# Attention context matmuls in visits of three and four key tiles, six shared places for probability tiles, and a fixed split of the sum's adds

## What was changed

The context matmuls are no longer done for one tile in each step: steps 4, 7 and 10 do three tiles each and step 1 of the next pass does the last four. All probability tiles, the short last one too, go round six places. GpSimd adds the tiles 1 to 9 and VectorE 10 to 12 (before, GpSimd 4 or 5 of the 12, alternating). The 32 chunks are spread alike in every pass, three or four a step in steps 1 to 10, one or two of them between the halves of the scores and after them, the rest behind the context matmuls. The last tile's context matmul and its add use the 65 rows that exist.

```diff
-RING = 4
-LAG = 2
+RING = 6
+
+PV_AT = {1: ((-1, 9), (-1, 10), (-1, 11), (-1, 12)), 4: ((0, 0), (0, 1), (0, 2)), 7: ((0, 3), (0, 4), (0, 5)), 10: ((0, 6), (0, 7), (0, 8))}
+SUM_AT = 2
...
-CHUNK_PLAN = (
-    ((0, 0, 1), (1, 0, 1), (1, 1, 0), (1, 0, 0), (1, 0, 0), (1, 0, 1), (1, 0, 0), (1, 1, 0), (1, 0, 1), (1, 0, 1)),
...
+CHUNK_PLAN = {1: (0, 0, 2), 2: (1, 1, 1), 3: (1, 1, 1), 4: (1, 1, 2), 5: (1, 1, 1), 6: (1, 1, 1), 7: (1, 1, 2), 8: (1, 1, 1), 9: (1, 1, 1), 10: (1, 1, 2)}
...
-POOL_ADDS = ((2, 4, 5, 8, 10), (2, 4, 5, 8, 10), (2, 5, 8, 10), (2, 4, 6, 8, 10))
+POOL_ADDS = range(1, 10)
...
-        probs = sb("probs", [P, RING + 2, 2 * QC])
+        probs = sb("probs", [P, RING, 2 * QC])
...
-        def slot(q, t):
-            return t % RING if t < NK - 1 else RING + q % 2
+        def slot(b, q, t):
+            return ((b * NQ + q) * NK + t) % RING
...
+                g = (b * NQ + q) * NK + t
+                if g >= RING:
+                    gq, gt = divmod(g - RING, NK)
+                    act.wait_ge(pv_done, at(pv_done, 0, g - RING + 1))
+                    if gt <= N_POOL:
+                        act.wait_ge(add_pool, at(add_pool, 0, gq * N_POOL + max(gt, 1)))
+                    else:
+                        act.wait_ge(add_dve, at(add_dve, 0, gq * N_DVE + gt - N_POOL))
...
-                score_tile(b, bp, q, t)
-                if has_next:
-                    for c in pieces[0]:
-                        chunk(nb, nbp, nq, c)
-                if t >= LAG:
-                    context(b, bp, q, t - LAG)
-                elif has_prev:
-                    context(pb_, pbp, pq, NK - LAG + t)
-                if t == LAG and has_prev:
+                for s in range(2):
+                    score_half(b, bp, q, t, s)
+                    if has_next:
+                        for c in pieces[s]:
+                            chunk(nb, nbp, nq, c)
+                for back, tile in PV_AT.get(t, ()):
+                    if back == 0:
+                        context(b, bp, q, tile)
+                    elif has_prev:
+                        context(pb_, pbp, pq, tile)
+                if t == SUM_AT and has_prev:
                     total(pb_, pq)
                 if has_next:
-                    for c in pieces[1]:
+                    for c in pieces[2]:
                         chunk(nb, nbp, nq, c)
```

More of the change, by code:

```diff
@@ L57 @@
 CH_AT = (0, 400, 800, L - CH)
-RING = 4
-LAG = 2
+RING = 6
+PV_AT = {1: ((-1, 9), (-1, 10), (-1, 11), (-1, 12)), 4: ((0, 0), (0, 1), (0, 2)), 7: ((0, 3), (0, 4), (0, 5)), 10: ((0, 6), (0, 7), (0, 8))}
+SUM_AT = 2
 NPC = 32
-CHUNK_PLAN = (
[4 rows of a table removed]
-)
-PIECES = {}
[L72 to L79, removed]
+CHUNK_PLAN = {1: (0, 0, 2), 2: (1, 1, 1), 3: (1, 1, 1), 4: (1, 1, 2), 5: (1, 1, 1), 6: (1, 1, 1), 7: (1, 1, 2), 8: (1, 1, 1), 9: (1, 1, 1), 10: (1, 1, 2)}
+PIECES = {}
+_c = 0
+for _t, _places in CHUNK_PLAN.items():
+    PIECES[_t] = []
+    for _n in _places:
+        PIECES[_t].append(tuple(range(_c, _c + _n)))
+        _c += _n
+assert _c == NPC
 PIECES_END = 10
@@ L92, in ring_uses @@
             for t in range(NK):
-                pieces = PIECES.get((q, t), ((), (), ())) if nb < NB else ((), (), ())
+                pieces = PIECES.get(t, ((), (), ())) if nb < NB else ((), (), ())
                 if t == 0 and nb < NB:
                     uses.append(("qp", nb, nq))
-                uses += [("mx", nb, nq, c) for c in pieces[0]]
-                if t == LAG and (b or q):
+                uses += [("mx", nb, nq, c) for c in pieces[0] + pieces[1]]
+                if t == SUM_AT and (b or q):
                     uses.append(("sum", b, q - 1) if q else ("sum", b - 1, NQ - 1))
-                uses += [("mx", nb, nq, c) for c in pieces[1]]
+                uses += [("mx", nb, nq, c) for c in pieces[2]]
                 if t == NK - 2 and nb < NB:
                     uses.append(("nmT", nb, nq))
-                uses += [("mx", nb, nq, c) for c in pieces[2]]
     return uses + [("sum", NB - 1, NQ - 1)]
@@ L107 @@
 M_NTH = {use: i // M_BANKS + 1 for i, use in enumerate(ring_uses())}
-POOL_ADDS = ((2, 4, 5, 8, 10), (2, 4, 5, 8, 10), (2, 5, 8, 10), (2, 4, 6, 8, 10))
-ADD_PLACE = ((1, 1, 1, 1, 1, 1, 1, 1, 1, 1, 1, 1, 1), (1, 1, 1, 1, 1, 1, 1, 1, 1, 1, 1, 1, 1), (1, 1, 1, 1, 1, 1, 1, 1, 1, 1, 1, 1, 1), (1, 1, 1, 1, 1, 1, 1, 1, 1, 1, 1, 1, 1))
+POOL_ADDS = range(1, 10)
+N_POOL = len(POOL_ADDS)
+N_DVE = NK - 1 - N_POOL
 A_USES = [("x1T", 0), ("kT", 1), ("qT", 0), ("v", 1)]
@@ L321, in decoder @@
         p_ready = [sem(f"p_ready{s}", NQ * NK) for s in range(2)]
-        pv_done, add_done = sem("pv_done", NQ * NK), sem("add_done", NQ * (NK - 1))
+        pv_done = sem("pv_done", NQ * NK)
+        add_pool, add_dve = sem("add_pool", NQ * N_POOL), sem("add_dve", NQ * N_DVE)
         pv_out, ctx_ready = sem("pv_out", NQ), sem("ctx_ready", NQ)
@@ L574, in add @@
                     pool.wait_ge(p_ready[s], at(p_ready[s], b, q * NK + t + 1))
-                pool.wait_ge(add_done, at(add_done, b, q * (NK - 1) + t - 1))
-                pool.tensor_tensor(acc[q % 2][:, :], acc[q % 2][:, :], probs[:, slot(q, t), :], ALU.add).then_inc(add_done, 1)
+                a = acc[q % 2]
+                if t == 1:
+                    if b or q >= 2:
+                        sb_, sq = before(b, q, 2)
+                        pool.wait_ge(m_full[M_BANK["sum", sb_, sq]], M_NTH["sum", sb_, sq])
+                    pool.tensor_tensor(a[:, :], probs[:, slot(b, q, 0), :], probs[:, slot(b, q, 1), :], ALU.add).then_inc(add_pool, 1)
+                else:
+                    pool.wait_ge(add_pool, at(add_pool, b, q * N_POOL + t - 1))
+                    pool.tensor_tensor(a[:, :], a[:, :], probs[:, slot(b, q, t), :], ALU.add).then_inc(add_pool, 1)
             def a_tick(b, bp, k):
@@ L595, in step @@
                     q_copy_high(nb, nq)
-                if t - 1 in POOL_ADDS[q]:
+                if t - 1 in POOL_ADDS:
                     add(b, q, t - 1)
@@ L611, in step @@
                     rope(b + 1, 1 - bp, ROPE_AT[n])
-            pool.wait_ge(cst, 16)
+            pool.wait_ge(cst, 15)
             pool.wait_ge(tab_loaded, 64)
@@ L766, in step @@
                     act.wait_ge(sc_full[s], at(sc_full[s], b, q * NK + t + 1))
-                    act.activation(probs[0:m, slot(q, t), s * QC:(s + 1) * QC], p_sc[0:m, s, :], ACT.Exp).then_inc(p_ready[s], 1)
+                    act.activation(probs[0:m, slot(b, q, t), s * QC:(s + 1) * QC], p_sc[0:m, s, :], ACT.Exp).then_inc(p_ready[s], 1)
                 if t == 0 and has_next:
                     q_highs(nb, nq)
-                if t == 1 and not (first(b) and q == 0):
+                if t == 2 and not (first(b) and q == 0):
                     pv_evac(*((b, q - 1) if q else (b - 1, NQ - 1)))
-                if t == LAG and not (first(b) and q == 0):
+                if t == SUM_AT and not (first(b) and q == 0):
                     sums_out(*((b, q - 1) if q else (b - 1, NQ - 1)))
@@ L785, in pv_evac @@
                 evac(ctx_raw[:, :], p_pv[:, :]).then_inc(pv_out, 1)
-            act.wait_ge(cst, 16)
+            act.wait_ge(cst, 15)
             for n, (dst, m) in enumerate(((wqT, 0), (wkT, 0), (wvT, 0))):
@@ L1018, in add @@
                     dve.wait_ge(p_ready[s], at(p_ready[s], b, q * NK + t + 1))
+                if t == N_POOL + 1:
+                    dve.wait_ge(add_pool, at(add_pool, b, (q + 1) * N_POOL))
+                else:
+                    dve.wait_ge(add_dve, at(add_dve, b, q * N_DVE + t - N_POOL - 1))
                 a = acc[q % 2]
[L1020 to L1028, removed]
+                m = tile_rows(t)
+                dve.tensor_tensor(a[0:m, :], a[0:m, :], probs[0:m, slot(b, q, t), :], ALU.add).then_inc(add_dve, 1)
             def invert(b, q):
@@ L1039, in step @@
                 has_prev = not (first(b) and q == 0)
-                pieces = PIECES.get((q, t), ((), (), ()))
+                pieces = PIECES.get(t, ((), (), ()))
                 n = q * NK + t
@@ L1046, in step @@
                     add(pb_, pq, NK - 1)
-                adds = t >= 2 and t - 1 not in POOL_ADDS[q]
-                if adds and ADD_PLACE[q][t] == 0:
-                    add(b, q, t - 1)
                 if t == 0 and has_next:
@@ L1052, in step @@
                 if has_next:
-                    for c in pieces[0]:
+                    for c in pieces[0] + pieces[1]:
                         chunk_max(nb, nq, c)
-                if adds and ADD_PLACE[q][t] == 1:
+                if t >= 2 and t - 1 not in POOL_ADDS:
                     add(b, q, t - 1)
@@ L1059, in step @@
                 if has_next:
-                    for c in pieces[1]:
+                    for c in pieces[2]:
                         chunk_max(nb, nq, c)
-                if adds and ADD_PLACE[q][t] == 2:
-                    add(b, q, t - 1)
                 if has_next:
-                    if t == PIECES_END and not pieces[2]:
```

(19 more changed lines are left out.)

1 line of the change is left out of this document (removed), and 3 rows, old and new, of the table CHUNK_PLAN.

## The program it belongs to

```python
scores = jnp.einsum('bhsr,bhlr->bhsl', q_r, k_r)   # 16 heads, 256 queries, 1601 keys
attn = jax.nn.softmax(scores, axis=-1)
ctx_c = jnp.einsum('bhsl,bld->bhsd', attn, kv_rope)
...
x = x + _L0_attn_ref(_layernorm(x, axis=-1), ...)
x = x + _L0_xattn_ref(_layernorm(x, axis=-1), ctx_512, ...)
x = x + _L0_ffn_ref(_layernorm(x, axis=-1), ...)
```

## The kernel as it stood

| | before |
|---|---|
| median of 3 runs | 1896.59 us |
| profiled execution | 1893.52 us, span 1891.8 us |
| TensorE busy | 1690.2 us (89%) |
| VectorE busy | 1217.2 us (64%) |
| ScalarE busy | 854.5 us (45%) |
| GpSimd busy | 693.3 us (37%) |
| mean granted TensorE clock | 0.952 |

### Its profile

One profiled execution on the slowest core, in us unless ns is written; L12 is line 12 of the kernel. 1 busy time (PEld: TensorE's weight loads), 2 busy tenths in 40 slices (PEclk: granted clock), 3 DMA queues, 4 the chain that ended last, 5 costly groups with the idle time before them and its releaser, 6 DMA issues.

```text
span 1891.8 us, 23253 instructions
## 1 busy us (share of the span) xinstructions
PE 1690.2 (89%) x7915; PEld 973.4 (51%) x7930; DVE 1217.2 (64%) x2071; ACT 854.5 (45%) x1946; POOL 693.3 (37%) x468
## 2 busy tenths in 40 slices
PE   6888998988999798988989889998989889897994
PEld 3555565545555365545555456454655456554542
DVE  4216756776666856777567766777567775677743
ACT  2542464435543454434644355434544355444441
POOL 3111543353334443352424443352433534342240
PEclk8997999999999999999999999998999999999997
DMA  7200000000000000000001000000000000000000
GB/s 181 77 20 14 7 1 7 21 6 12 7 6 21 6 7 7 21 7 12 7 1 27 1 12 7 6 21 12 1 7 21 6 12 7 4 9 1 18 7 11
DMA packets 59472, 30.11 MB, mean 16 GB/s; under 512 B 39644, under 2 KB 55004, under 8 KB 59356
## 3 DMA queue, kind: packets, MB, share of 16 engines
q1 hardware_dynamic: 59356, 28.63, 5.8%
HBM read 26.12 MB, written 2.23 MB: 15 GB/s over the span
## 4 chain that ended last, share of the span: by engine, by line
PE 58%; DVE 17%; issue 11%; POOL 7%; ACT 4%; DMA 2%; SPq 0%; POOLq 0%; DVEq 0%; ACTq 0%
PE p_pv L1335 14%; PE p_mx L1307 8%; PE p_sc L1326 8%; PE p_sc L1327 7%; DVE pmax L1005 4%; PE p_side L1142 4%; PE p_mx L1296 3%; DVE acc L1028 3%; POOL acc L576 3%; DVE xn L864 3%; PE p_side L1151 2%; PE p_side L1184 1%; PE p_mx L1344 1%; DVE qm L923 1%; PE p_side L1285 1%
## 5 line engine op out<-in xcount | busy, mean ns | idle before, releaser
L767 ACT ACTIVATE probs<-p_sc 128x512 f32<-128x512 f32 (+1 forms) x832 | 452.6, 598 | 462.8 <-PE p_sc L1327 395.6
L1005 DVE TENSOR_REDUCE pmax<-p_mx 128x1 f32<-128x402 f32 x1024 | 534.2, 567 | 187.6 <-PE p_mx L1307 186.4
L576 POOL TENSOR_TENSOR acc<-acc,probs 128x1024 f32<-128x1024 f32 x152 | 360.5, 2372 | 395.4 <-DVE acc L1028 241.6
L1335 PE MATMUL p_pv<-probs,kv 128*64 128x512 f32 x1664 | 455.2, 626 | 0.0
L1326 PE MATMUL p_sc<-Q,K 128*128 128x512 f32 (+1 forms) x832 | 362.8, 436 | 1.4 <-issue 1.1
L1307 PE MATMUL p_mx<-K,Q 128*128 128x402 f32 x1024 | 313.5, 387 | 50.6 <-DVE pmax L1005 46.7
L1327 PE MATMUL p_sc<-Q,K 128*128 128x512 f32 (+1 forms) x832 | 334.2, 402 | 0.0
L1307 PEld LDWEIGHTS p_mx<-K,Q 128*128 128x128 f32 x1024 | 180.1, 192 | 223.9 <-issue 117.0
L1028 DVE TENSOR_TENSOR acc<-acc,probs 128x1024 f32<-128x1024 f32 x200 | 270.9, 1354 | 32.6 <-POOL acc L576 26.6
L1326 PEld LDWEIGHTS p_sc<-Q,K 128*128 128x128 f32 (+1 forms) x832 | 155.8, 187 | 97.0 <-issue 44.5
L553 POOL TENSOR_TENSOR ps<-ps,s_inv 128x512 f32<-128x512 f32 x96 | 112.9, 1176 | 229.6 <-DVE s_inv L913 229.3
(11 more groups left out here) (203 smaller groups left out, 1749.9 us busy)
## 6 DMA issues: line engine op xcount, KB each, us to landing
sums<-r_dram SPq DMA_DIRECT2D x64, 128.0 KB, 2.8
kv_in<-in_ctx_dram SPq DMA_DIRECT2D x8, 384.0 KB
x_in<-in_x_dram SPq DMA_DIRECT2D x8, 256.0 KB, 3.1
out_dram<-xn SPq DMA_DIRECT2D x8, 256.0 KB, 2.2
qm<-in_L_ffn_w_gate_dram SPq DMA_DIRECT2D x2, 512.0 KB, 4.6
probs<-in_L_xattn_Wq_dram SPq DMA_DIRECT2D x8, 128.0 KB, 2.3
probs<-in_L_xattn_Wo_dram SPq DMA_DIRECT2D x8, 128.0 KB, 2.4
ctxT<-in_L_xattn_Wq_dram SPq DMA_DIRECT2D x8, 128.0 KB, 2.2
```

The costliest lines, as they stand in the source:

```text
L576: pool.tensor_tensor(acc[q % 2][:, :], acc[q % 2][:, :], probs[:, slot(q, t), :], ALU.add).then_inc(add_done, 1)
L767: act.activation(probs[0:m, slot(q, t), s * QC:(s + 1) * QC], p_sc[0:m, s, :], ACT.Exp).then_inc(p_ready[s], 1)
L1005: dve.tensor_reduce(pmax[q % 2][:, c // 4, c % 4:c % 4 + 1], m_bank("mx", b, q, c)[:, 0:CH], AX.X, ALU.max).then_inc(m_out[M_BANK["mx", b, ...
L1335: ins = pe.matmul(p_pv[s * DC:(s + 1) * DC, :], kv[bp][:, t, 0:DC], probs[:, slot(q, t), s * QC:(s + 1) * QC], start=t == 0, stop=t == NK ...
```

## On the chip

New time over old: 1.0031, so close to no change.

| | before | after |
|---|---|---|
| median | 1895.29 us (20 runs, 1893.74 to 1898.29) | 1901.24 us (20 runs, 1892.9 to 1908.52) |
| ratio, 95% interval | | 1.0031 (1.002 to 1.0041) |
| profiled execution | 1893.52 us, span 1891.8 us | span 1901.2 us |
| TensorE busy | 1690.2 us | 1649.8 us |
| VectorE busy | 1217.2 us | 1010.7 us |

The kernel became slower by 0.3%. TensorE has 40 us less busy time, VectorE 207 us less, GpSimd 303 us more, and none of it shows in the total.

What follows compares the result with a forecast made beforehand. TensorE was taken to set the pace, busy for 1690.2 of 1891.8 us. Merged visits 98, less 45 for mixed steps and 15 given back, made 38 us less: 1858 us, range 1815 to 1910.

Steps and rivals of the forecast that it cites:

- GpSimd's step is then 2.37 + 1.04 = 3.4 us, inside the 5.4 us of a mixed step.: GpSimd in mixed steps: an add of 2.37 us plus a normalisation of 1.04 us fits within the step.
- A gain per merged tile of 0.34 us: Context matmuls on TensorE: every tile that joins a visit saves about 0.34 us, 288 x 0.34 = 98 us at most.
- what the steps without context work give back: Scores wait for the exponentials in steps 11 and 12: 2 x 0.44 us in 32 passes, 28/52 of that, 15 us.
- No gain and no loss in the mixed steps: In about 24 of 52 steps a batch a four-engine chain sets the step: no gain, leaving about 53 us.
- my own sum: Whole kernel: 98 - 45 - 15 = 38 us less, about 1858 us.
- The way to the slow side that I named: Mixed stretches: chain lengthened 0.3 us in each of 192 mixed steps, 58 us, about 1917 us; slower by over 0.2% 0.24.
- VectorE's relief left out of the sum: VectorE drops from 232 adds to 96, about 184 us less; not counted, since it seldom ends a wait of TensorE.

Runs made afterwards that it cites:

- the best version: Against the kernel after: normalisation ahead of GpSimd's add, merged visits only in passes one and four, single ones in two and three; 1857.21 us, ratio 0.9774 to before.

## Afterwards

### Why the prediction was wrong

I forecast 1858 us, 38 us less, and the kernel took 1901.2 us, 0.3% more than before. The largest cause that the runs show: GpSimd's nine adds stand ahead of the self-attention's normalisation on the same engine and hold it up. With the add moved behind the normalisation in the same step ("the swap" below) and nothing else changed the kernel takes 1877.2 us, 24 us less than after and 1.0% less than before. That is 24 of the 43 us by which the forecast missed: some 15 are a wait of TensorE in one step of every second pass, some 8 a lower clock in the third pass, which went with it. The other 19 us are not put down to one cause; their main place is the second pass too, which takes 67.9 us with this order as well, against 63.8 before. (A batch has four passes of 13 steps, 0 to 51; in the second pass the feed-forward of one batch ends and the self-attention of the next begins.)

- **The step that failed: "GpSimd's step is then 2.37 + 1.04 = 3.4 us, inside the 5.4 us of a mixed step."** That is a sum of work, and what counted was the order. GpSimd is busy 35.2 of 68.9 us in a second pass after, so it has the time. But when the reciprocal, the normalisation's input, came at 907.28 it was in one add and had the next one, of 2.35 us, in front of the normalisation, which began at 911.19; TensorE idled 1.90 us for it. The Trainium skill says in "PSUM — Partial Sum Buffer", section "Engine vs sequencer instructions", that the queues of ScalarE, VectorE and GpSimd are strictly first in, first out. The trace agrees: the normalisation started 3.9 us after its input was there, with an add begun in between. TensorE's whole wait for the normalisation rose from 8.8 to 39.1 us, and the swap takes it to 25.2. The wait for the exponentials beside it, up from 2.6 to 19.0 us, is not of this order: it is 18.2 us with the swap, and 2.6 with single visits in place of the merged ones and the rest of the change kept.
- **A gain per merged tile of 0.34 us** was right as a price: three tiles take 2.80 us and four 3.66. What was mis-sized is what the steps without context work give back. I put 0.88 us a pass on steps 11 and 12, where the scores would wait for the exponentials, which leaves 9 x 0.34 - 0.88 = 2.2 us of gain in an unmixed pass (9 of its 13 tiles join a visit). It was 1.4 us against before, and 1.3 when the visits alone were undone. TensorE waits 0.43 us for the maximum in step 11 and 0.30 us for the exponentials ahead of step 1; the lengths of the steps that lost their visit, held against those with single visits less 1.2 us for the visit (1.55 against 0.86 us, 1.58 against 1.03 and 2.68 against 2.35), put 0.7, 0.55 and 0.3 us on the steps 11, 0 and 2, that is 1.6 us instead of 0.88. Step 12, half of my term, lost nothing (2.54 against 2.56).
- **No gain and no loss in the mixed steps** was too kind, and they are more than I counted: the plan gives an item of the self-attention or the feed-forward to 30 of the 52 steps (8 to 17 and 19 to 38), not 24, and with 30 my own sum gives some 30 us and not 38. Undoing the merged visits shortened the second pass from 70.1 to 67.7 us and the third from 65.7 to 64.5. In the third pass TensorE idles 6.9 us with merged visits, 4.8 with single ones, and the swap changes neither; what the swap gives there, 1.2 us, is TensorE's clock, granted at 1.00 on average instead of 0.98. In the second pass TensorE idles 7.0 us before, 12.2 after and 10.1 with the swap. What is left above the 7.0 us lies in the steps 24 and 25, which have neither context work nor an add of GpSimd (2.7 us of idle time against 0.9), and in the steps 17 to 19, where the feed-forward ends (6.5 against 5.0); single visits with the swap bring it back to 7.1. The way to the slow side that I named was 0.3 us more in each of 192 mixed steps, from uneven steps and a GpSimd always in the middle of an add. Both of its reasons are borne out, but not its spread: the second pass became 6.3 us longer and the third 1.1 us shorter.
- That the first, third and fourth pass gained 39 us together, near the 38 of my sum, is luck: the third stood in the sum with nothing, and the unmixed fourth gained less than forecast.
- **The chunks of the row maxima, now spread evenly over the steps, were left out of the sum.** With merged visits and nine adds their new places were worth 29 us: putting the chunks back where they had been made 1930.4 us. The parts hang together. From the kernel before, each of them alone is slower: merged visits 1912.8, the even spread 1902.7, the nine adds 1917.8 us. Merged visits with the spread take 1889.3, the spread with the adds 1892.6, all three 1901.2; so taking out the nine adds or the merged visits also turns the sign of the result, as the swap does. A step without context work has to get its filling from chunks: in the unmixed pass it takes 1.4 us with two, 1.5 with three and 2.2 to 2.4 with four in a row. An even spread leaves VectorE too much in a mixed pass as long as it has most of the adds. That last sentence is argued, from the second pass of 66.9 us with the spread alone.
- **VectorE's relief left out of the sum**, since VectorE seldom ended a wait of TensorE. The trace of before does not bear that reason out: two of its items, the chunk maxima and the negated maxima, ended the longest waits of TensorE, 46.7 and 38.0 us. Still its 207 us less of busy time bought little by itself (with the adds alone the second pass is 4.9 us longer, the others up to 0.8 us shorter). Beside the merged visits and the spread it is worth 1.9 us in the third pass and 1.0 us in the fourth.

What the change could have been: with the normalisation first and merged visits only in the first and fourth pass the kernel takes 1857.2 us in the median of five runs (1846.5 to 1857.9), 2.3% less than before.

### What to carry to other kernels

When work moves to an engine that has time to spare, look at what stands behind it in that engine's program: an item that a chain of several engines waits for has to come first, and the bulk after it. Batching visits to save their fixed price pays where TensorE runs gapless and other work fills the emptied steps; where a chain sets the step, it takes away the filler. A schedule fitted by hand is to be judged as a whole, since here three parts that were each slower alone made 1857 us when they were placed pass by pass and in the right order. And before a shorter step is called a shorter wait, look at its idle time and its granted clock: a third of what the swap gave here was clock.

### What the runs showed of the hardware

GpSimd's normalisation of 512 columns has two durations (minimum, median and maximum in ns, after and before):

```profile
L547 POOL TENSOR_TENSOR ps<-ps,s_inv x96: 1038/1039/1988, 79.8 to 1627.5; 128x512 f32<-128x512 f32 x96
```

```profile
L553 POOL TENSOR_TENSOR ps<-ps,s_inv x96: 1032/1039/1990, 78.2 to 1610.2; 128x512 f32<-128x512 f32 x96
```

It is 1.99 us long where VectorE's add of two tiles in SBUF began some 0.14 us ahead of it: 14 times in 96 before, 21 after. Otherwise it takes 1.04 us, alone, beside a VectorE reduction out of PSUM, and also where VectorE's add begins while it runs, which before happened 35 times some 0.79 us after its start; then the add is the longer one, 1.33 us instead of 1.22. Timeline of the kernel before, GpSimd and VectorE:

```profile
463.75 1.04 POOL L553 TENSOR_TENSOR ps<-ps,s_inv 128x512 f32<-128x512 f32 x1
...
464.54 1.34 DVE L1028 TENSOR_TENSOR acc<-acc,probs 128x1024 f32<-128x1024 f32 x1
...
471.87 1.23 DVE L1028 TENSOR_TENSOR acc<-acc,probs 128x1024 f32<-128x1024 f32 x1
472.01 1.99 POOL L553 TENSOR_TENSOR ps<-ps,s_inv 128x512 f32<-128x512 f32 x1 [2.59 <-DVE s_inv L913]
```

The one that began first keeps its time, and the other ends late: the normalisation 0.90 us after the end of the add, the add 1.08 us after the end of the normalisation. The Trainium skill has this in "GPSIMD Engine Reference", section "8. Key points": GpSimd shares its interfaces to SBUF with VectorE and they contend when a VectorE instruction has two SBUF inputs. The trace agrees, with 0.95 us more for a normalisation that begins second.

The same program also took one of two lengths in the second pass, batch by batch (66.8 or 69.8 us with the normalisation first). The difference lies in the steps 17 to 19, where the feed-forward ends, and it is TensorE's clock. These three steps in the third and in the fourth batch of that run (length, busy times of TensorE, its weight loads, VectorE, ScalarE and GpSimd, granted clock, DMA share, GB/s):

```profile
641.56:661.13 19.57, 13.11 (x68) 7.45 (x67) 14.14 (x31) 7.95 (x11) 9.82 (x4) 0.91 0.04 14
856.73:879.16 22.43, 15.99 (x68) 8.42 (x67) 14.14 (x31) 7.95 (x11) 9.82 (x4) 0.77 0.04 12
```

TensorE idles 6.4 to 6.5 us in both, and the other engines are busy for the same times; with 0.77 of the clock instead of 0.91 TensorE takes 2.9 us longer for the same matmuls. Whole runs of the best version fell into two groups as well, 1846.5 and 1847.5 us with a mean granted clock of 0.961 and 0.959, and 1857.2 to 1857.9 us with 0.954 to 0.955. With single visits beside the swap the two lengths, 63.1 and 67.3 us, differ by a wait too: in the long ones TensorE waits 2.4 us in step 19 for one of VectorE's chunk maxima. What makes a batch take the one course or the other stays open.
